# Five engines' stage lists of a four-block graph-network kernel, drawn anew

## The chip, the cores and the metric

The kernel runs on one core of a Trainium2 chip. The metric is the time of one execution on the device in microseconds (us). The engines are TensorE (PE in the profile, with PEld for its weight loads), VectorE (DVE), ScalarE (ACT), GpSimd (POOL) and SyncE (SP), which issues most of the transfers. TensorE's granted clock has two levels in this profile, 2.4 GHz (1.00) and 1.2 GHz (0.50).

## The reference

The input `x` is 16 graphs x 512 nodes x 128 features. Four blocks follow, each `x = layernorm(x + block(x))`, with one 512x512 adjacency matrix `adj`:

```
block 0: h = relu(x Wl + adj (x Wn) + b1); h = relu(h Wl' + adj (h Wn') + b2); (x + h) / 2
block 1: h = x Wfc + b; 8 times: h += dt * (alpha/2 (adj h - h) + h w_eff - h + x)
block 2: x scaled by row sums of adj and of softmax(relu(v1 v2)), 7 copies, times W
block 3: attention over 256 edges (4 heads): gather both ends, leaky_relu, softmax by segment,
         weighted sum, scatter, times W_out
```

All arithmetic counts as float32. The kernel keeps that precision by splitting each operand into a high part (fp32r) and a low part (what the high one lacks) and adding three products.

## The kernel before

**Groups.** The 16 graphs are four groups of 4 graphs. Group 0 and 2 use the buffers and PSUM banks of stream 0, groups 1 and 3 those of stream 1 (4 banks each). A prologue `w` prepares what all groups share: the transposed adjacency `BTH`, powers of matrices for block 1 (stages `r2`, `r3`, `rt`, `pw0` to `pw2`, `sums`, `end`), weights, the softmax of block 2 (`soft`), the sorted edges of block 3 (`edges`, `one_hot`, `picked`).

**Stages of a group.** In order of the data:

- block 0: `x0` and `t0` split the input and its transpose, then `neigh1`, `conv1`, `triple`, `pair2`, `neigh2`, `norm.0`
- block 1: `split1`, `t1`, `step1`, `split2`, `step2`, `tz.b` and `lot.b` for b = 0 to 3, `giant1`, `split3`, `giant2`, `norm.1`
- block 2: `t2`, `l2.0` to `l2.3`, `norm.2`
- block 3: `x3` (x goes to DRAM and the rows of the edges' ends are gathered from it), `gather`, `qv`, `score`, `spread`, `wout`, `scatter`, `norm.3`, and the store

A stage has a part on each engine that takes part in it: in `lot.b` PE makes the products, ACT copies them out of PSUM, DVE subtracts to get the low part. `stats.i` is POOL's part of layernorm i (a power of -0.5, L636), `norm.i` the scaling by ACT (L919) and DVE (L1206, L1209). `split1` to `split3` are a copy by ACT (L687) and a subtraction by POOL (L613). In block 2 DVE adds the copies up (L1299 to L1304) and takes statistics (L1191). `awake.n` is n products whose result nobody reads.

**What sets the order.** `own_order` holds one list for each engine; an entry is group, stage and index (`1.l2.2`, `w.rt`). The function `run` emits each engine's instructions in the order of its list:

```
for name in own_order[engine].split():
    group, what, *index = name.split(".")
```

An engine executes its list strictly in order. Between the engines there are only semaphores: a stage waits for the values it needs, for the last reader of its PSUM bank and for buffers. So an entry whose values are late holds up all that stands behind it on its engine. The semaphores' targets follow from the data's order (`pe_order`, `act_order` and so on), not from `own_order`.

Lines that the texts below name: L1590 the first products of a stage with the adjacency, L1603 and L1604 the others, L1435 to L1445 the prologue's products with it, L1461 the transposes of `w.rt`, L1380 products of `conv1`, `pair2`, `lot`, `l2`, `qv`, `score`, `spread`, `wout`, `scatter`, L1580 and L1660 transposes, L1687 the products of `giant1` and `giant2`, L1028 and L1047 DVE's part of `w.r3` and `w.rt`, L1109 DVE's part of `w.sums`, L1163 low parts out of PSUM, L1215 `t0`, L1221 `neigh1`, L1256 `step1` and `step2`, L1310 DVE's part of `x3`, L1319 `qv`, L1328 to L1344 `score`, L662 the gathers from DRAM.

Of the kernel before, what the change touches and what calls it, by code (L numbers as in the profile page):

```python
# [34 lines left out]
def build_program(nc, t, out):  # L35
# [16 lines left out]
    with ctx:  # L52
# [281 lines left out]
        def w_numbered(steps):  # L334
# [43 lines left out]
            "scalar": """w.adj w.low w.lowt w.v 0.x0 w.rowsum w.lmat 0.t0 0.neigh1 w.pw0 w.r2 w.pw1 0.conv1 0.triple w.pw2
                w.rt 0.pair2 1.x0 0.norm.0 1.t0 0.split1 1.neigh1 0.t1 0.split2 1.conv1 1.triple
                w.end 0.tz.0 1.pair2 0.tz.1 0.lot.0 0.tz.2 w.weights 0.lot.1 0.tz.3 w.soft 0.lot.2  # L380
                1.norm.0 1.split1 0.lot.3 1.t1 0.split3 1.split2 0.norm.1 1.tz.0 0.t2 1.tz.1 1.lot.0
                1.tz.2 0.l2.0 0.l2.1 0.l2.2 0.l2.3 w.picked 1.lot.1 1.tz.3 0.norm.2 1.lot.2 1.lot.3
                0.gather 0.qv 1.split3 0.score 1.norm.1 0.wout 1.t2 1.l2.0 1.l2.1 0.norm.3 2.x0 2.t0
                1.l2.2 1.l2.3 2.neigh1 2.conv1 2.triple 2.pair2 1.norm.2 2.norm.0 2.split1 1.gather
                1.qv 1.score 1.wout 2.t1 2.split2 2.tz.0 2.tz.1 1.norm.3 3.x0 2.lot.0 2.tz.2 3.t0
                3.neigh1 3.conv1 3.triple 2.lot.1 3.pair2 2.tz.3 2.lot.2 2.lot.3 3.norm.0 3.split1
                2.split3 3.t1 3.split2 3.tz.0 3.tz.1 2.norm.1 3.lot.0 3.tz.2 2.t2 3.lot.1 3.tz.3
                3.lot.2 3.lot.3 2.l2.0 2.l2.1 2.l2.2 3.split3 2.l2.3 2.norm.2 3.norm.1 3.t2 3.l2.0
                3.l2.1 3.l2.2 3.l2.3 2.gather 3.norm.2 2.qv 2.score 2.wout 3.gather 3.qv 3.score
                3.wout 2.norm.3 3.norm.3""",  # L390
            "vector": """w.adj w.low w.chk w.w0 w.v w.lmat w.pw0 0.t0 0.neigh1 w.r2 w.pw1 w.pw2 w.r3 0.pair2 w.rt 0.neigh2
                0.norm.0 w.sums 1.t0 1.neigh1 0.step1 0.t1 0.step2 w.end 0.tz.0 1.pair2 0.tz.1
                0.lot.0 0.tz.2 w.weights 0.lot.1 0.tz.3 w.soft 1.neigh2 0.lot.2 1.norm.0 0.lot.3
                w.edges w.one_hot 1.step1 0.giant1 w.picked 1.t1 0.giant2 1.step2 0.norm.1 1.tz.0
                0.t2 1.tz.1 1.lot.0 1.tz.2 0.l2.0 0.l2.1 0.l2.2 0.l2.3 1.lot.1 1.tz.3 0.norm.2
                1.lot.2 1.lot.3 0.x3 1.giant1 0.gather 0.qv 0.score 1.giant2 0.spread 1.norm.1
                0.wout 1.t2 0.scatter 1.l2.0 1.l2.1 0.norm.3 2.t0 1.l2.2 2.neigh1 1.l2.3 2.pair2
# [1390 lines left out]
```

## Time and profile before

| | |
|---|---|
| time, median of 3 runs (lowest, highest) | 685.09 us (684.54, 687.49) |
| the profiled execution | 684.92 us |
| its span | 683.1 us |
| mean granted clock of TensorE | 0.93 |
| busy: PE, DVE, ACT, POOL | 572.6, 461.0, 341.0, 226.6 us |
| chain that ended last | PE 61%, DVE 24%, ACT 6%, POOL 4%, issue 3%, DMA 1% |
| DMA | 24.60 MB, mean 36 GB/s |

The profiled execution is 1.8 us longer than its span, which runs from the first to the last instruction, and lies 0.2 us from the median. Busy time says how long an engine had an instruction under way. The chain of waits is followed back from the last instruction and names at each step the engine that the next one waited for.

### The profile page before, as it was taken

How to read it: one execution, taken by the hardware profiler on the slowest of the kernel's cores; microseconds unless marked ns; L12 is line 12 of the kernel's file. 1: busy time of each engine (PE TensorE's matmuls, PEld its weight loads, DVE VectorE, ACT ScalarE, POOL GpSimd, SP SyncE). 2: the span in 40 equal slices, each digit the busy share in tenths (PEclk: the TensorE clock that was granted, in tenths of full speed). 3: DMA queues.
4: the chain of work that ended last, by engine and by line, in shares of the span. 5: the costliest groups of instructions: out<-in, count | busy, mean ns of one | idle time of the engine just before them, and what ended most of it. 6: DMA issues, size and time to landing. Idle time of an engine off the chain costs nothing.

```text
span 683.1 us, 9229 instructions
## 1 busy us (share of the span) xinstructions
PE 572.6 (84%) x2958; PEld 488.7 (72%) x2958; DVE 461.0 (67%) x1256; ACT 341.0 (50%) x805; POOL 226.6 (33%) x223
## 2 busy tenths in 40 slices
...
DMA packets 28549, 24.60 MB, mean 36 GB/s; under 512 B 3786, under 2 KB 22730, under 8 KB 28500
## 3 DMA queue, kind: packets, MB, share of 16 engines
...
## 4 chain that ended last, share of the span: by engine, by line
PE 61%; DVE 24%; ACT 6%; POOL 4%; issue 3%; DMA 1%; SPq 0%; ACTq 0%; DVEq 0%; POOLq 0%
PE bank L1380 32%; PE bank L1687 12%; DVE stats L1191 6%; PE bank L1604 5%; PE bank L1603 4%; PE bank L1580 2%; PE bank L1590 2%; ACT XF L919 2%; PE bank L1660 2%; POOL small L636 2%; DVE XF L1284 1%; ACT ZH L687 1%; DVE XF L1243 1%; DVE XF L1238 1%; POOL ZL L613 1%
## 5 line engine op out<-in xcount | busy, mean ns | idle before, releaser
L613 POOL TENSOR_TENSOR ZL<-XF,ZH 128x512 fp32r<-128x512 f32 x64 | 82.7, 1326 | 150.8 <-ACT ZH L687 150.8
L636 POOL TENSOR_TENSOR small<-small,minus_half 128x8 f32<-128x8 f32 x32 | 54.9, 1716 | 201.7 <-DVE small L1184 201.7
L919 ACT ACTIVATE XF<-XF,small 128x128 f32<-128x128 f32 x128 | 52.1, 485 | 81.6 <-POOL small L638 54.4
L687 ACT ACTIVATE ZH<-bank 128x128 fp32r<-128x128 f32 (+1 forms) x112 | 35.3, 321 | 97.4 <-PE bank L1380 96.8
L1163 DVE TENSOR_TENSOR ZL<-bank,ZH 128x128 fp32r<-128x128 f32 (+1 forms) x112 | 37.9, 346 | 68.1 <-ACT XF L687 59.2
L1380 PE MATMUL bank<-QH,YR 128*128 128x384 f32 x256 | 75.9, 337 | 0.0
L1604 PE MATMUL bank<-ZL,BTH 128*128 128x512 f32 x192 | 71.3, 402 | 0.0
L1603 PE MATMUL bank<-ZH,BTH 128*128 128x512 f32 x144 | 58.4, 406 | 1.4 <-POOL ZL L613 1.1
L1191 DVE BATCH_NORM_STATS2 stats<-XF 128x6 f32<-128x128 f32 x256 | 55.9, 281 | 2.2
L1687 PE MATMUL bank<-ZH,RH 128*128 128x512 f32 x128 | 51.1, 399 | 2.2 <-POOL ZL L613 1.7
L1687 PE MATMUL bank<-ZH,RL 128*128 128x512 f32 x128 | 50.7, 396 | 0.0
L1687 PE MATMUL bank<-ZL,RH 128*128 128x512 f32 x128 | 50.6, 396 | 0.0
L1380 PEld LDWEIGHTS bank<-QH,YR 128*128 128x128 f32 x256 | 47.3, 188 | 0.0
L1380 PE MATMUL bank<-VH,TH 128*128 128x384 f32 (+1 forms) x128 | 41.0, 320 | 7.2 <-ACT Z L687 6.3
L687 ACT ACTIVATE TH<-bank 128x512 fp32r<-128x512 f32 x48 | 25.5, 602 | 38.5 <-PE bank L1580 26.7
L687 ACT ACTIVATE ZH<-XF 128x512 fp32r<-128x512 f32 x64 | 37.5, 628 | 14.0 <-PE bank L1687 14.0
L1604 PEld LDWEIGHTS bank<-ZL,BTH 128*128 128x128 f32 x192 | 37.2, 194 | 8.9
L1380 PE MATMUL bank<-QL,YR 128*128 128x384 f32 x128 | 43.2, 337 | 0.0
L1380 PE MATMUL bank<-VL,TH 128*128 128x384 f32 (+1 forms) x128 | 40.4, 315 | 0.0
L1380 PE MATMUL bank<-VH,TL 128*128 128x384 f32 (+1 forms) x128 | 40.2, 314 | 0.0
L687 ACT ACTIVATE Y<-bank 128x256 f32<-128x256 f32 (+1 forms) x97 | 35.1, 419 | 9.6 <-PE bank L1380 6.3
L1603 PEld LDWEIGHTS bank<-ZH,BTH 128*128 128x128 f32 x144 | 27.8, 193 | 9.8 <-issue 2.3
...
## 6 DMA issues: line engine op xcount, KB each, us to landing
...
Z<-x_rows,ends_at POOLq DMA_INDIRECT x16, 3.6
...
```

What stands on the lines that cost most here:

```text
L613: g.tensor_tensor(lo, whole, raw(hi), ALU.subtract).then_inc(pool_done[s], 1)
L636: g.tensor_tensor(sm[:, 6, :], sm[:, 5, :], minus_half[:, :], ALU.pow).then_inc(pool_done[s], 1)
L687: return A.activation(out_, in_, ACT.Copy, **more)
L919: A.activation(to[s][:, a, b, :], src[s][:, a, b, :], ACT.Identity, bias=sm[:, 0, at_c:at_c + 1], scale=sm[:, 6, at_c:at_c + 1]).then_inc( ...
L1163: ins = (v.tensor_tensor(lo, part, raw(hi), ALU.subtract) if shift is None else v.scalar_tensor_tensor(lo, part, shift, raw(hi), ALU.add, ...
L1191: v.bn_stats(stats[s][:, a * GB + b, :], src[s][:, a, b, :]).then_inc(dve_done[s], 1)
L1380: last = T.matmul(out_, lhs_t, rhs, start=n == 0, stop=n == len(terms) - 1)
L1580: last = T.transpose(bank[s][b][:, block_of(a)], X[s][:, a, b, :], ident[:, :])
L1590: T.matmul(bank[s][a][:, :], *operands(a, 0, BTH, ZH), start=True, stop=False)
L1603: T.matmul(bank[s][a][:, :], *operands(a, m, BTH, ZH), start=False, stop=False)
L1604: last = T.matmul(bank[s][a][:, :], *operands(a, m, BTH, ZL), start=False, stop=m == NB - 1)
L1687: last = T.matmul(bank[s][a][:, :], lhs_t, rhs, start=m == 0 and i == 0, stop=m == NB - 1 and i == 2)
```

## The change

All five lists but that of SyncE are drawn anew: the same entries in another order, no instruction more or fewer. The list of SyncE is unchanged. Two lines of TensorE's list as they were and as they are:

```
-            "tensor": """w.adj w.low w.chk w.v 0.neigh1 w.pw0 w.r2 w.pw1 0.conv1 w.pw2 w.r3 w.rt 0.pair2 0.neigh2 1.neigh1
+            "tensor": """w.adj w.low w.chk w.v 0.neigh1 w.pw0 w.r2 0.conv1 w.pw1 w.pw2 0.pair2 0.neigh2 w.r3 w.rt 1.neigh1
```

The places where entries change sides, from front to end of the program:

- Place A, prologue: `w.r3` and `w.rt` now stand behind `0.pair2` and `0.neigh2` (PE, DVE), `0.conv1` ahead of `w.pw1`. On ACT `1.x0` and `1.t0` stand ahead of `0.norm.0` and behind `w.rt`; on POOL `w.sv` ahead of `0.x0`, and `1.x0` behind `0.stats.0`.
- Place B: `1.pair2`, which stood between `0.tz.0` and `0.tz.1`, now stands between `0.tz.3` and `w.soft` (PE, ACT, DVE).
- `w.one_hot` behind `1.step1` (DVE), `w.edges` ahead of `1.split1` (POOL), `w.picked` ahead of `1.split2` instead of behind `0.l2.3` (ACT).
- Place C: `0.l2.0` to `0.l2.2` ahead of `1.lot.0` instead of behind `1.tz.2` (PE, ACT, DVE); `1.giant1` behind `0.qv` (DVE).
- Place D, where the groups of turn 1 begin: `1.l2.2` ahead of `2.x0`, and `1.l2.3` ahead of `2.t0` (ACT); `1.l2.2` ahead of `0.norm.3` and `2.t0` (DVE); `2.awake.5` ahead of `1.gather` (PE).
- Place E: `2.t2`, `2.l2.0`, `2.l2.1` and `2.l2.2` are spread between `3.tz.1` and `3.lot.2` instead of standing behind `3.tz.2` and `3.lot.3`; `2.norm.1` ahead of `3.tz.0` (ACT, DVE).
- Place F, the end: `2.gather` between `3.l2.1` and `3.l2.2`, `2.qv` ahead of `3.norm.2` (ACT, DVE).

Place A on DVE, before. `small` holds the layernorm's figures, `L1206` is `0.norm.0`, `L1109` is `w.sums`, `L1215` is `1.t0`:

```order
L1180 SCALAR_TENSOR_TENSOR small<-small 128x8
L1183 TENSOR_SCALAR small<-small 128x8
L1184 TENSOR_SCALAR small<-small 128x8
L1206 TENSOR_SCALAR XF<-XF,small 128x128 x8
L1109 SCALAR_TENSOR_TENSOR SV<-FJV,SV 128x128 x7
L1109 SCALAR_TENSOR_TENSOR SV<-XF,SV 128x128 x21
```

And now:

```order
L1184 TENSOR_SCALAR small<-small 128x8
L1028 SCALAR_TENSOR_TENSOR L__56<-bank_0,cols,L__56 128x512
L1028 SCALAR_TENSOR_TENSOR L__56<-bank_1,cols,L__56 128x512
L1028 SCALAR_TENSOR_TENSOR L__56<-bank_2,cols,L__56 128x512
L1028 SCALAR_TENSOR_TENSOR L__56<-bank_3,cols,L__56 128x512
L1047 TENSOR_TENSOR RL<-bank_0,RH 128x4x128
L1047 TENSOR_TENSOR RL<-bank_1,RH 128x4x128
L1047 TENSOR_TENSOR RL<-bank_2,RH 128x4x128
L1047 TENSOR_TENSOR RL<-bank_3,RH 128x4x128
L1206 TENSOR_SCALAR XF<-XF,small 128x128 x8
L1109 SCALAR_TENSOR_TENSOR SV<-FJV,SV 128x128 x7
```

`w.r3` (L1028) and `w.rt` (L1047) have come in between the statistics of `0.neigh2` and `0.norm.0`.

Place D on ACT, before. `Z_52<-bank` are the copies of `1.l2.2`, `ZH<-XF` is `2.x0`, `TH<-XT_54` is `2.t0`, `L919` is `0.norm.3`:

```order
L919 ACTIVATE XF<-XF,small 128x128 x8
L687 ACTIVATE ZH<-XF 128x512 x4
L687 ACTIVATE TH<-XT_54 128x512 x4
L687 ACTIVATE Z_52<-bank_0 128x3x128
L687 ACTIVATE Z_52<-bank_1 128x2x128
```

And now:

```order
L919 ACTIVATE XF<-XF,small 128x128 x8
L687 ACTIVATE Z_52<-bank_0 128x3x128
L687 ACTIVATE Z_52<-bank_1 128x2x128
L687 ACTIVATE Z_52<-bank_2 128x3x128
L687 ACTIVATE Z_52<-bank_3 128x2x128
L687 ACTIVATE Z_52<-bank_0 128x3x128
L687 ACTIVATE Z_52<-bank_1 128x2x128
L687 ACTIVATE Z_52<-bank_2 128x3x128
L687 ACTIVATE Z_52<-bank_3 128x2x128
L687 ACTIVATE ZH<-XF 128x512 x4
L687 ACTIVATE Y<-bank_0 128x3x128
```

The eight copies of `1.l2.2` have come ahead of the splits of the next group's input, and those of `1.l2.3` (`Y<-bank`) ahead of the second split.

Place F on DVE, before. `L1163 TL<-bank` is `2.gather`, `L1209` is `3.norm.2`, `L1319` is `2.qv`, `L1328` begins `2.score`:

```order
L1184 TENSOR_SCALAR small<-small 128x8
L1163 TENSOR_TENSOR TL<-bank_0,TH 128x512
L1163 TENSOR_TENSOR TL<-bank_1,TH 128x512
L1163 TENSOR_TENSOR TL<-bank_2,TH 128x512
L1163 TENSOR_TENSOR TL<-bank_3,TH 128x512
L1209 TENSOR_SCALAR XF<-XF,small 128x128 x8
L1319 SCALAR_TENSOR_TENSOR Y<-Y 128x256 x4
L1328 SCALAR_TENSOR_TENSOR XF<-edge,bank_0 16x256
```

And now:

```order
L1183 TENSOR_SCALAR small<-small 128x8
L1184 TENSOR_SCALAR small<-small 128x8
L1319 SCALAR_TENSOR_TENSOR Y<-Y 128x256 x4
L1209 TENSOR_SCALAR XF<-XF,small 128x128 x8
L1328 SCALAR_TENSOR_TENSOR XF<-edge,bank_0 16x256
L1331 SCALAR_TENSOR_TENSOR XF<-edge,XF 16x256
```

The four rows of `2.gather` have gone ahead of the sums of `3.l2.2` (18 rows further up), and `2.qv` ahead of `3.norm.2`.

## Rows read from the trace of the kernel before

**Rows 1.** The page: span and busy time of the engines.

```profile
span 683.1 us, 9229 instructions
PE 572.6 (84%) x2958; PEld 488.7 (72%) x2958; DVE 461.0 (67%) x1256; ACT 341.0 (50%) x805; POOL 226.6 (33%) x223
```

**Rows 2.** Windows: stretch, its length, busy time by engine, granted clock, DMA.

```profile
core 0: us, PE busy (x) PEld busy (x) DVE busy (x) ACT busy (x) POOL busy (x), PEclk, DMA share, GB/s
78.40:99.50 21.10, 13.32 (x55) 10.01 (x55) 19.46 (x47) 12.21 (x23) 10.55 (x11) 0.84 0.00 0
...
142.20:159.10 16.90, 15.35 (x47) 9.41 (x46) 9.47 (x30) 7.55 (x18) 0.00 (x0) 0.80 0.05 8
...
319.40:357.20 37.80, 28.34 (x154) 24.91 (x152) 34.80 (x77) 27.05 (x61) 22.79 (x18) 0.91 0.15 44
```

**Rows 3.** Timeline, place A: start, length, engine, line, tiles [idle before <-releaser].

```profile
63.27 1.17 PE L1590 MATMUL bank<-ZH,BTH 128*128 128x512 f32 x4 [1.09 <-DVE ZL L1163]
85.67 2.05 PE L1590 MATMUL bank<-ZH,BTH 128*128 128x512 f32 x4 [7.23 <-POOL ZL L613]
97.25 2.54 PE L1580 MATMUL bank<-ident,XF 128*128 128x128 f32 x16 [0.52 <-DVE XF L1256]
...
82.35 9.16 DVE L1109 SCALAR_TENSOR_TENSOR SV<-XF,SV 128x128 f32<-128x128 f32 x21
...
83.42 0.62 ACT L687 ACTIVATE ZH<-XF 128x512 fp32r<-128x512 f32 x1
...
84.12 5.26 POOL L613 TENSOR_TENSOR ZL<-XF,ZH 128x512 fp32r<-128x512 f32 x4 [4.36 <-ACT ZH L687]
```

**Rows 4.** Timeline of PE at place B: `w.soft` and the first products of `1.neigh2`.

```profile
143.54 3.22 PE L1380 MATMUL bank<-late 10*128 10x512 f32 x6 [0.71 <-ACT late L687]
147.47 2.07 PE L1380 MATMUL bank<-late 10*128 10x512 f32 x2 [0.71 <-DVE cols L1146]
149.47 2.08 PE L1590 MATMUL bank<-ZH,BTH 128*128 128x512 f32 x4
```

**Rows 5.** Timeline of ACT at `w.picked` and of PE at `1.tz.3`.

```profile
244.34 1.28 ACT L748 ACT_TABLE_LOAD   x1
...
251.27 1.09 PE L1660 MATMUL bank<-ident,XF 128*128 128x128 f32 x8 [1.15 <-DVE ZL L1163]
```

**Rows 6.** Timeline of DVE, ACT and PE at place D.

```profile
320.51 0.75 DVE L1304 SCALAR_TENSOR_TENSOR XF<-Z,cols 128x512 f32<-128x512 f32 x1
...
324.18 1.64 DVE L1304 SCALAR_TENSOR_TENSOR XF<-Y,cols 128x512 f32<-128x512 f32 x1
...
342.99 1.04 DVE L1299 SCALAR_TENSOR_TENSOR Y<-Y,cols 128x512 f32<-128x512 f32 x1
...
322.99 2.18 ACT L687 ACTIVATE ZH<-XF 128x512 fp32r<-128x512 f32 x4
...
327.67 0.69 PE L1380 MATMUL bank<-VH,TH 128*128 128x384 f32 x1 [6.34 <-ACT Z L687]
...
352.90 0.36 PE L1380 MATMUL bank<-w2H,TH 128*128 128x256 f32 x1 [1.11 <-DVE XF L1231]
```

**Rows 7.** Timeline of PE at place E, stage `3.tz.3`.

```profile
530.04 0.66 PE L1660 MATMUL bank<-ident,XF 128*128 128x128 f32 x4 [0.60 <-DVE ZL L1163]
```

**Rows 8.** Timeline of DVE, PE and POOL at place F.

```profile
614.65 2.48 DVE L1163 TENSOR_TENSOR TL<-bank,TH 128x512 fp32r<-128x512 f32 x4
617.04 2.13 DVE L1209 TENSOR_SCALAR XF<-XF,small 128x128 f32<-128x128 f32 x8
...
624.42 0.68 DVE L1328 TENSOR_TENSOR_SCAN XF<-edge,bank 16x256 f32<-16x256 f32 x1 [2.60 <-PE bank L1380]
...
634.57 1.28 DVE L1310 TENSOR_TENSOR Z<-Z 128x512 f32<-128x512 f32 x2
...
615.48 0.55 PE L1380 MATMUL bank<-TH,gH 128*128 128x256 f32 x1 [5.72 <-DVE TL L1163]
...
626.19 0.95 POOL L662 DMA_INDIRECT Z<-x_rows,ends_at  x1 [0.30 <-issue]
```

More of the change, by code:

```diff
@@ L378, in build_program @@
[L378 to L397, printed above, removed]
+            "tensor": """w.adj w.low w.chk w.v 0.neigh1 w.pw0 w.r2 0.conv1 w.pw1 w.pw2 0.pair2 0.neigh2 w.r3 w.rt 1.neigh1
+                0.step1 1.awake.7 0.t1 1.conv1 0.step2 w.end 0.tz.0 0.tz.1 0.lot.0 0.tz.2 w.weights
+                0.lot.1 0.tz.3 1.pair2 w.soft 1.neigh2 0.lot.2 0.lot.3 1.step1 w.edges 0.giant1 1.t1
+                0.awake.4 w.picked 0.giant2 1.step2 1.tz.0 0.t2 1.tz.1 0.l2.0 0.l2.1 0.l2.2 1.lot.0
+                1.tz.2 0.l2.3 1.lot.1 1.tz.3 1.lot.2 1.lot.3 1.giant1 0.gather 0.qv 0.score 1.giant2
+                0.spread 0.wout 1.t2 0.scatter 1.l2.0 1.l2.1 1.l2.2 1.l2.3 2.neigh1 2.conv1 2.pair2
+                2.neigh2 2.awake.5 1.gather 1.qv 1.score 2.step1 1.spread 1.wout 2.t1 1.scatter
+                2.step2 2.tz.0 2.tz.1 2.lot.0 2.tz.2 3.neigh1 3.conv1 2.lot.1 3.pair2 2.tz.3 2.lot.2
+                3.neigh2 2.lot.3 2.giant1 3.step1 3.t1 2.giant2 3.step2 3.tz.0 3.tz.1 2.t2 3.lot.0
+                3.tz.2 2.l2.0 3.lot.1 2.l2.1 3.tz.3 2.l2.2 3.lot.2 3.lot.3 3.giant1 2.l2.3 3.giant2
+                3.t2 3.l2.0 3.l2.1 2.gather 3.l2.2 3.l2.3 2.qv 2.score 2.spread 2.wout 3.gather 3.qv
+                2.scatter 3.score 3.spread 3.wout 3.scatter""",
```

43 lines of the change are left out of this document (26 added, 17 removed).

## The prediction

> **What bounds the kernel now.** I read the page first, then a table of windows, then the timelines of each engine around PE's idle stretches, and put the stages' names to the rows by counting instructions along the lists. PE is busy for 84% of the span and DVE for 67% [rows 1]; the chain of waits gives them 61% and 24%. So in most of the program PE simply works through its list, and re-ordering that work gives nothing. The lists can give or take time only where PE waits, or where it works at half clock. The reader is to see in the windows that such places are few and that DVE fills them: from 78.4 to 99.5 DVE is busy for 19.46 of 21.10 us while PE has 13.32, from 319.4 to 357.2 DVE has 34.80 of 37.80 us against PE's 28.34 [rows 2]. The windows' mean clocks 0.84, 0.80 and 0.91 are in each case 6.8 us at 1.2 GHz (21.10 x 0.16 x 2, and so on) [rows 2]: TensorE falls to the lower level some microseconds after it has run out of dense work, and what it does in that time counts double. I go through the places in the order of the program; minus is a gain.
>
> **Place A, to `0.t1`: -1.3.** Before, PE idles 7.23 us ahead of `0.step1` at 85.67, and waits for POOL's low parts of `0.split1` [rows 3], whose inputs hang on `0.norm.0`. Moving `w.r3` and `w.rt` (9.6 us of PE) behind `0.neigh2` brings `0.neigh2` forward, but not by 9.6: `0.pair2` must wait for ACT's `0.conv1` and `0.triple` and then runs at DVE's pace, so I put its start at 55.4 instead of 63.27 [rows 3]. DVE ends its statistics 14.1 us after that start, as before, at 69.5; now `w.r3` and `w.rt` stand there ahead of `0.norm.0`, and `w.rt` must wait for transposes: DVE's `0.norm.0` ends at 77.9 against 80.8. Behind it stands `w.sums`, whose larger part takes 9.16 us [rows 3] because 21 small sums run beside POOL; one more POOL subtraction beside them costs 0.8. So DVE reaches `0.step1` at 94.3 instead of 96.4, -2.1, and PE's `0.t1` at 97.25 waits for exactly that [rows 3]. PE's own path: `1.x0` is now late on ACT, POOL's low parts of it come at 79.5, `1.neigh1` ends at 85.0 and `0.step1` at 92.8, instead of 95.1, if the clock is full. But PE has only scraps to do from 71 to 79.5, and the 6.8 us of lower clock may now lie on `1.neigh1` and cost up to 3.1. Bounds -2.1 and +0.4; I take -1.3, the nearer to DVE's path. ACT begins `0.split1` at about 82 instead of 83.42 and POOL at 82.5 instead of 84.12 [rows 3], so neither is late.
>
> **Place B, to the end of `1.neigh2`: +1.1.** `1.pair2` covered the latency of `0.tz.0` (PE to ACT to DVE to `0.lot.0`) and now covers nothing: `0.tz.1` has to wait for DVE's last `w.end` (0.3) and `0.lot.0` for `0.tz.0` (0.4). Nor does `w.soft` get shorter: it is a chain of PE, ACT and DVE that takes 5.93 us from 143.54 to 149.47 with PE idle 0.71 twice [rows 4], and its first copy now stands on ACT behind the copies of `1.pair2`. Its last product takes 2.07 us at 1.2 GHz, as do the products of `1.neigh2` behind it [rows 4]; I expect the lower clock at the same place, since PE ends its dense work at about the same time. A and B together are then -0.2. Bounds for B: +1.5, and -2.0 if `1.neigh2` meets the full clock (9.6 us against 7.6).
>
> **Small moves between: 0.** `w.one_hot` is 2.7 us later, and so is the gather from the adjacency that it starts; it has some 4 us of slack before DVE's `w.picked`. `w.edges` on POOL fills idle time.
>
> **Place C, to `0.score`: -0.6.** `w.picked` needs a table load of 1.28 us on ACT [rows 5]. It stood ahead of the copies of `1.lot.1`, and PE waited 1.15 for `1.tz.3` [rows 5]. Now it stands ahead of `1.split2`, where POOL is busy with `0.split3` for longer than ACT is late. DVE's `0.l2.3` takes half of that gain back, as it now delays the low parts of `1.lot.1`. Bounds 0 and -1.2. The Trainium skill, page ScalarE: Activation LUTs, section What ACT_TABLE_LOAD costs, counts 2.66 us for a switch, a drain of 1.38 us behind the load included. The trace shows `w.picked` directly behind the load, so I use 1.28; by the page both the gain here and the delay of `1.split2` would be 1.4 larger, an estimate, and the latter would just begin to reach POOL.
>
> **Place D, to `2.neigh2`: -2.2.** PE idles 6.34 us in `1.l2.2` until 327.67, for a bank that ACT empties only after `0.norm.3`, `2.x0` (322.99, 2.18 us) and `2.t0`, as long again [rows 6]. With the copies of `1.l2.2` first, PE goes on at 323.5, and its clock need not fall. `1.l2.3` meets `2.x0` and ends at 330.9 instead of 334.9. But the place is DVE's: its stretch has no gap. It must still add up `1.l2.2`, and now does it beside POOL's `2.x0`. The sum at L1304 takes 0.75 alone and 1.64 beside POOL [rows 6]; three such sums cost +2.7, while `1.l2.1` saves the 2.9 that it lost to POOL before. `2.neigh1` on DVE, which waited for PE, ends at 340.3, so the sums of `1.l2.3` start 2.7 earlier than at 342.99 [rows 6]. They run again beside POOL, and `2.pair2`, where PE waited 1.11 for DVE at 352.90 [rows 6], comes 2.2 earlier. Bounds -3.5 (all of PE's 4.0 but DVE's rest) and -0.5. `2.awake.5` now stands in idle time; the rows do not show what it was worth behind `1.gather`, so 0, bounds 0 and +1.7.
>
> One rule speaks on this. The sums have two inputs in SBUF and slow down beside POOL [rows 6]. The page GPSIMD Engine Reference of the Trainium skill, section Specifications, lists the SBUF interfaces as shared with VectorE, with contention for VectorE instructions that have two SBUF inputs. By it every one of `1.l2.2`'s sums and the small statistics would pay; I price three of four, and by the page D would come to about -1.0, an estimate.
>
> **Place E, to `3.giant1`: -1.1.** PE is without a gap here but for waits on the ends of `lot` and `tz`, as the 0.60 at 530.04 [rows 7]. With `2.t2` and `2.l2` spread between them each wait has cover: the 0.6 there and some 0.5 ahead of `3.lot.0`. DVE's `2.l2.1` ends just in time (541.4) for the third chunk of `3.lot.2` (543.2). Bounds -1.5 and 0.
>
> **Place F, the end: -2.7.** DVE's list sets the time. `2.qv` on PE waits 5.72 us for `2.gather`'s low parts and then runs at half clock (0.55 for the first product) [rows 8]; `2.score` on DVE waits 2.60 more at 624.42 [rows 8]. Now the 2.48 us of `2.gather` [rows 8] come before `3.l2.2`, the sum of DVE's work stays, and `2.qv` on PE is over at 613.5, 3.6 before DVE ends `3.l2.3` at 617.1. DVE then has `2.qv` (1.4) and `3.norm.2` (2.13) [rows 8], during which PE's `2.score` (2.4) runs: DVE starts `2.score` at 621.0, -3.4. `3.norm.2` ends 1.5 later than before, and with it the last gather, issued at 626.19, goes to 627.7; DVE's sum of the gathered rows moves from 634.57 to 631.2 [rows 8], so the transfer keeps 3.5 us. I take off 0.7 for the chance that PE, idle from 613.5, computes `2.score` at 1.2 GHz. Bounds -0.5 and -4.5.
>
> **Sum.** -1.3 + 1.1 - 0.6 - 2.2 - 1.1 - 2.7 = -6.8. The durations are from the profiled execution, 684.9 us (span 683.1 and 1.8 around it), 0.2 from the median: 678.1 us.
>
> **Rivals.**
> - *Gains swallowed* (chance 0.22): the clock's lower stretches and DVE eat A and D, as each has one gap to close and a fuller DVE behind it. For it speaks that DVE has 1.6 us free in A and 3.0 in D [rows 2]; against it that DVE waited for PE in both. A and B +0.4, D -0.5, C, E and F together -2: 682.8.
> - *Contention* (0.10): sums of `1.l2.2`, `1.l2.3` and `w.sums` all meet POOL; 4 more sums of 0.9 us [rows 6] and small ones. D comes to +0.8 and A to -0.5: 681.9.
> - *Slower* (0.10), by the granted clock alone: each lower stretch of 6.8 us that falls on dense products costs up to 3.4. The moved idle times put one on `1.neigh1` and `0.step1`, one on `1.gather` to `1.qv` behind the moved `awake`, and one on `2.score` and after. One reduces the gain, two undo it, and from three on the kernel is slower. For it: the windows at A, B and D each hold such a stretch now [rows 2]; against it: those are there already, and only a further one costs. Price 3 x 3.4 - 6.8 = +3.4, 688.3.
> - The forecast (0.58): 674 to 681.5.
>
> **Range and chances.** The forecast's own range is 674 to 681.5; with the first two rivals, and a little of the bounds of D and F below, 8 in 10 lie in 672 to 684. About 0.5% (3.4 us) is what a measurement tells from no change. Faster than 681.7: the forecast and a part of the second and third case, 0.68. Within 0.5%: 0.23. Slower than 688.5: 0.09.
>
> **What would show it.** A: PE's idle time ahead of `0.step1` gone, a smaller one ahead of `1.neigh1`, `0.t1` at about 95.9. B: PE waits ahead of `0.lot.0`, `w.soft` as long as before. C: the table load at about 200, `1.tz.3` waits 0.6. D: no wait over 2.5 us in `1.l2.2`, sums of `1.l2.2` at 1.65 us, `2.neigh2` at about 354.3 (357.3 less A to D). F: `2.qv` at full clock, DVE's wait ahead of `2.score` under 1 us. The prediction is wrong if `0.neigh2` is not brought forward, if DVE's chain in D is as long as before, or if the gathers of `3.x3` land too late.

## The result, and the profile after

The changed kernel takes 682.46 us (median of 10 runs, 680.25 to 684.08) against 686.25 of the kernel before on the same chips (10 runs, 684.54 to 687.49): ratio 0.9946, 95% interval 0.9932 to 0.9960. That is 3.8 us less (0.54%), where 6.8 us (1.0%) were forecast. The sign was right, the size was not, and 682.46 lies above the forecast's own range of 674 to 681.5.

The profiled execution took 680.82 us. The page of the changed kernel, answering [rows 1]:

```profile
span 679.0 us, 9229 instructions
PE 576.0 (85%) x2958; PEld 486.1 (72%) x2958; DVE 463.8 (68%) x1256; ACT 340.8 (50%) x805; POOL 228.2 (34%) x223
```

The span fell by 4.1 us, but PE is busy for 3.4 us more and DVE for 2.8 more, with the same instructions. Idle time was removed, and something less than half of it was spent again on slower instructions. The windows of the changed kernel, the first three answering [rows 2] and the last one at the end of the program, say where:

```profile
core 0: us, PE busy (x) PEld busy (x) DVE busy (x) ACT busy (x) POOL busy (x), PEclk, DMA share, GB/s
75.60:97.00 21.40, 19.92 (x72) 15.32 (x73) 21.15 (x47) 12.07 (x24) 11.15 (x9) 0.86 0.00 1
143.00:159.40 16.40, 15.60 (x47) 9.16 (x47) 9.93 (x34) 7.45 (x18) 0.00 (x0) 0.79 0.05 10
319.00:356.40 37.40, 29.60 (x155) 24.41 (x153) 36.91 (x77) 26.95 (x61) 23.90 (x18) 0.95 0.16 48
614.20:634.70 20.50, 12.93 (x40) 8.31 (x41) 13.28 (x30) 3.62 (x10) 6.40 (x6) 0.50 0.32 103
```

In the first and the third window DVE is now busy all the time (21.15 of 21.40, 36.91 of 37.40 us), with the same number of instructions as before (47 and 77) and 1.7 and 2.1 us more of time in them. And from 614.2 to 634.7 TensorE runs at its lower level (1.2 GHz) without a break.

**Place by place.** The executions differ by up to 2 us in their first microseconds, whatever the kernel: the end of `w.r2` comes 0.2 to 2.0 us later than in the profile of before. So I time everything from the end of `w.r2` on. Each number below is by how much a place became longer than in the kernel before: A to the start of `0.t1`, B to the end of `1.neigh2`, C to `0.score`, D to `2.neigh2`, E to `3.giant1`, F to DVE's start of `2.score`, and the rest to the end of `3.norm.3`, all read from the timelines. Each row is one execution. Some matmul records are missing from the traces, and starts are uncertain by 0.1 to 0.2 us for it.

```
                  A     B     C     D     E     F   rest   sum
forecast        -1.3  +1.1  -0.6  -2.2  -1.1  -2.7    0   -6.8
changed         -0.5  +0.5  -0.5  -0.5  -1.8  -1.5   0.0  -4.3
d_undone        -0.5  +0.8  -0.4  +0.2  -0.4  -1.7  -0.9  -2.9
d_nopool        +1.0  +1.6  -1.0  -2.1  -1.9  -1.3  -0.1  -3.8
d_l23_first     -0.5  +0.5  -0.5  +4.5  -0.1  -1.3   0.0  +2.6
x0_early        +1.0  +0.4  -0.3  -0.6  -1.7  -1.5   0.0  -2.7
ab_undone        0.0  +0.5  -0.4  -0.5  -1.8  -1.2  -0.1  -3.5
ef_only          0.0  -0.1  -0.3  +0.1  -1.8  -0.7  -0.6  -3.4
pair2_back      -0.5 +10.2  -0.3  -0.4  -1.8  -1.2  -0.1  +5.9
b_undone        -0.5  +0.5  -0.4  -0.5  -1.7  -1.2   0.0  -3.8
a_nopool        -3.5  +0.8  -0.7  -0.5  -1.7  -1.2  -0.1  -6.9
a_norm_first    -2.3  +0.2  -0.3  -0.5  -1.7  -0.8  -0.6  -6.0
f_awake1        -0.5  +0.5  -0.4  -0.5  -1.9  -3.5  -0.7  -7.0
f_awake2        -0.5  +0.8  -0.6  -0.5  -1.8  -3.3  -1.2  -7.1
best_end        -0.5  +0.8  -0.6  -0.4  -1.9  -3.3  -2.3  -8.2
best_all        -0.6  +0.8  -0.5  -0.8  +0.5  -3.6  -4.9  -9.1
best_both       -1.3  +0.9  -0.8  +1.2  -1.6  -3.6  -2.5  -7.7
```

The second line against the first is the case: A, D and F lack 0.8, 1.7 and 1.2 us, B and E came out better by 0.6 and 0.7. The rest of the table is from the experiments. It also shows how far one execution can be trusted: of nine kernels with the changed lists in A, eight have -0.5 there and one, `d_nopool`, has +1.0; the columns B, E and F differ by 0.9 to 1.8 us between kernels with the same lists there, where the lower stretches of the clock fall otherwise. The kernel before took 685.8 to 686.3 us beside the experiments, so two of them are best compared by their ratios to it. In the rows of the experiments the line numbers are higher by up to 3 (L1165 for L1163), as their lists are set in more lines.

### The profile page after: what moved, and what is told of

Same layout as the page of the kernel before. It is cut to its first block, busy times and chain, and to the rows that moved or that the text cites. A ratio compares the mean times of both kernels' runs of the same rounds, so it can differ in the third digit from the quotient of the medians.

```text
span 679.0 us, 9229 instructions
## 1 busy us (share of the span) xinstructions
PE 576.0 (85%) x2958; PEld 486.1 (72%) x2958; DVE 463.8 (68%) x1256; ACT 340.8 (50%) x805; POOL 228.2 (34%) x223
## 4 chain that ended last, share of the span: by engine, by line
PE 57%; DVE 30%; ACT 6%; issue 3%; POOL 2%; DMA 1%; SPq 0%; ACTq 0%; DVEq 0%; POOLq 0%
PE bank L1380 29%; PE bank L1687 12%; DVE stats L1191 6%; PE bank L1604 4%; PE bank L1603 3%; PE bank L1580 2%; ACT ZH L687 2%; DVE SV L1109 2%; PE bank L1660 1%; DVE XF L1284 1%; DVE XF L1360 1%; PE bank L1590 1%; DVE XF L1304 1%; POOL ZL L613 1%; PE bank L1445 1%
## 5 line engine op out<-in xcount | busy, mean ns | idle before, releaser
L919 ACT ACTIVATE XF<-XF,small 128x128 f32<-128x128 f32 x128 | 52.2, 485 | 77.5 <-POOL small L638 63.8
L1163 DVE TENSOR_TENSOR ZL<-bank,ZH 128x128 fp32r<-128x128 f32 (+1 forms) x112 | 37.4, 344 | 68.4 <-ACT XF L687 58.3
```

The costliest lines, as they stand in the source:

```text
L919: A.activation(to[s][:, a, b, :], src[s][:, a, b, :], ACT.Identity, bias=sm[:, 0, at_c:at_c + 1], scale=sm[:, 6, at_c:at_c + 1]).then_inc( ...
L1163: ins = (v.tensor_tensor(lo, part, raw(hi), ALU.subtract) if shift is None else v.scalar_tensor_tensor(lo, part, shift, raw(hi), ALU.add, ...
```

## The experiments

**D: what the sums lose.** DVE at place D in the changed kernel, answering the sums in [rows 6]:

```profile
326.58 0.75 DVE L1299 SCALAR_TENSOR_TENSOR Z<-Z,cols 128x512 f32<-128x512 f32 x1
327.25 1.81 DVE L1300 SCALAR_TENSOR_TENSOR Z<-Z,cols 128x512 f32<-128x512 f32 x1
...
340.22 0.84 DVE L1299 SCALAR_TENSOR_TENSOR Y<-Y,cols 128x512 f32<-128x512 f32 x1
340.99 1.77 DVE L1300 SCALAR_TENSOR_TENSOR Y<-Y,cols 128x512 f32<-128x512 f32 x1
...
347.35 1.24 DVE L1176 TENSOR_TENSOR small<-stats 128x8 f32<-128x8 f32 x1
```

Three sums of 0.75 us take 1.7 to 1.8 as soon as POOL works, and three operations of 0.17 on 8 numbers take 1.15 to 1.24. `1.l2.3` as a whole takes 11.0 us on DVE; before, it took 9.1. The first experiment takes POOL's work away from beside it.

```diff
 def neigh1(turn, s):   # and the same in conv1
+    n = N // 8 if (turn, s) == (1, 0) else N
-    low_part(s, ZL[s][:, :, b, :], y4(s, b), ZH[s][:, :, b, :])
+    low_part(s, ZL[s][:, :, b, 0:n // NB], y4(s, b)[:, :, 0:n // NB], ZH[s][:, :, b, 0:n // NB])
```

> The changed kernel, but in 2.neigh1 and 2.conv1 POOL subtracts only an eighth of each low part (the other seven eighths are left out, so these values are stale). Theory contention (the sums of 1.l2.3 are slow only because POOL works beside them): DVE's 1.l2.3 takes 4.7 us instead of 11.0, its sums 0.75 each instead of 1.7, DVE is ready for 2.pair2 about 6 us earlier, and PE's own chain (2.neigh1, 2.conv1, 2.pair2) takes over as the limit, so that 2.neigh2 comes 3 to 4 us earlier than in the changed kernel (352.5 to 353.5 instead of 356.4): about 679. Rival (the sums are slow by themselves or wait for ACT's copies): 1.l2.3 stays at 9 to 11 us and 2.neigh2 at 356.

Measured: 682.15 us (8 runs). DVE's `1.l2.3` takes 5.0 us:

```profile
343.87 0.81 DVE L1302 SCALAR_TENSOR_TENSOR Y<-Y,cols 128x512 f32<-128x512 f32 x1
344.61 0.81 DVE L1304 SCALAR_TENSOR_TENSOR Y<-Y,cols 128x512 f32<-128x512 f32 x1
...
352.33 0.42 DVE L1165 TENSOR_TENSOR ZL<-bank,ZH 128x256 fp32r<-128x256 f32 x1 [4.09 <-ACT ZH L689]
```

and then it waits 4.09 us: PE's chain is the next limit, as this theory had it. Place D comes to -2.1 instead of -0.5: 1.6 us less, where 3 to 4 were expected, so a part of the miss against 679 lies in D. The rest lies mainly in A and B, places before the edit, where this execution is 1.5 and 1.1 us longer than the changed kernel; what is known of that stands at the end. The run takes away two things at once: what DVE's sums ran beside, and most of POOL's own work, for which PE's `2.conv1` waits. So it doesn't show yet which of the two held place D.

```diff
 scalar   - ... 0.norm.3 1.l2.2 2.x0 1.l2.3 2.t0 2.neigh1
          + ... 0.norm.3 2.x0 2.t0 1.l2.2 1.l2.3 2.neigh1
 vector   - ... 1.l2.1 1.l2.2 0.norm.3 2.t0 2.neigh1
          + ... 1.l2.1 0.norm.3 2.t0 1.l2.2 2.neigh1
```

> The changed kernel with place D as it was before: ACT does 2.x0 and 2.t0 ahead of the copies of 1.l2.2, DVE 0.norm.3 and 2.t0 ahead of the sums of 1.l2.2. Theory (the place is worth only what the traces show between 0.score and 2.neigh2, 0.5 us): 0.5 us slower than the changed kernel, about 683.0, with the 6 us wait in PE's 1.l2.2 back. Rival (the place is worth the 2.2 us forecast and something else in the changed kernel took it back): 684.7. On DVE the time of 1.l2.3 goes back from 11.0 to 9.1 us.

Measured: 683.17 us (10 runs, ratio 0.9963, interval 0.9950 to 0.9975), 0.7 above the changed kernel by the medians and 1.2 by the ratios. D goes from -0.5 to +0.2 and `1.l2.3` back to 9.2 us on DVE. So the move is worth 0.7 us by the stages and not 2.2. The profiled execution also shows `1.qv` in 4.6 us instead of 3.1, as its clock was low from 383.6 to 387.0; that is in its column E, and no move of this run is there.

```diff
 vector   - 1.l2.2 0.norm.3 2.t0 2.neigh1 1.l2.3 2.pair2
          + 1.l2.2 1.l2.3 0.norm.3 2.t0 2.neigh1 2.pair2
```

> The changed kernel with DVE's sums of 1.l2.3 right behind those of 1.l2.2, ahead of 0.norm.3, 2.t0 and 2.neigh1. POOL has nothing to do there, so the sums take 4.7 us instead of 11.0. Theory 1 (DVE's amount of work, contention included, sets place D): DVE reaches 2.pair2 some 5 us earlier and 2.neigh2 comes 2 to 3 us earlier: 680. Theory 2 (there are two chains of nearly one length: DVE's sums beside POOL, and 2.t0, 2.neigh1 on DVE, then the low parts on ACT and POOL, then PE's 2.conv1 and 2.pair2): the second is now 4.7 us later at its start, POOL begins 2.neigh1 at 344 instead of 339.2, and 2.neigh2 comes 3 to 4.5 us later in spite of sums at full speed: 686.

Measured: 688.59 us (10 runs), theory 2, at a higher price than the 686 expected. The sums run free of POOL (4.9 us), D is 5.0 us longer than in the changed kernel (3 to 4.5 were expected) and E 1.7 longer, and the end is 6 us later. PE and DVE wait for the other chain:

```profile
345.76 0.77 PE L1382 MATMUL bank<-ZH,w1H 128*128 128x512 f32 x1 [6.00 <-POOL ZL L615]
...
356.72 0.42 DVE L1165 TENSOR_TENSOR ZL<-bank,ZH 128x256 fp32r<-128x256 f32 x1 [11.33 <-ACT ZH L689]
```

Where the two chains end in the changed kernel, its rows show:

```profile
337.82 2.47 DVE L1221 TENSOR_TENSOR Y<-bank,r_row 128x512 f32<-128x512 f32 x4
...
351.18 0.42 DVE L1163 TENSOR_TENSOR ZL<-bank,ZH 128x256 fp32r<-128x256 f32 x1
...
350.68 0.92 ACT L687 ACTIVATE ZH<-bank 128x256 fp32r<-128x256 f32 x3
...
339.24 6.38 POOL L613 TENSOR_TENSOR ZL<-Y,ZH 128x512 fp32r<-128x512 f32 x4 [5.63 <-ACT ZH L687]
345.58 5.50 POOL L613 TENSOR_TENSOR TL<-Y,TH 128x512 fp32r<-128x512 f32 x4
```

and in the kernel before:

```profile
337.81 0.68 DVE L1221 TENSOR_TENSOR Y<-bank,r_row 128x512 f32<-128x512 f32 x1
...
351.22 1.20 ACT L687 ACTIVATE ZH<-bank 128x256 fp32r<-128x256 f32 x4
...
339.23 2.61 POOL L613 TENSOR_TENSOR ZL<-Y,ZH 128x512 fp32r<-128x512 f32 x2 [9.78 <-ACT ZH L687]
```

DVE begins `2.neigh1` at 337.8 and POOL at 339.2 in both: before, DVE's `2.neigh1` waited for PE; now PE is ready 3.8 us earlier, but DVE has done the sums of `1.l2.2` first. So the end of POOL's work hardly moved (351.1 and 351.6), and `1.l2.3`, started 2.8 us earlier, spent 1.8 of them beside it.

But longer sums alone did not hold D. DVE's `2.pair2` (351.18) subtracts what ACT's `2.pair2` (350.68) copies. Where DVE plainly waits for this copy it starts 0.51 us after it: 351.82 and 352.33 in `d_nopool`, 356.21 and 356.72 in `d_l23_first`. In the changed kernel it starts 0.50 after it, so the copy came no earlier than the sums ended: with sums of 9.1 us instead of 11.0 `2.pair2` would have come at the same time. What brings the copy is the other chain, and POOL loses in it too. Beside DVE's sums its four low parts of `2.neigh1` take 6.38 us, against 4.99 in `d_l23_first` without them, and PE starts the four parts of `2.conv1` every 1.70 us behind them (340.66, 342.36, 344.06, 345.76) instead of every 1.40. PE begins `2.conv1` 1.5 us earlier than before (340.66 against 342.18), 0.9 of that is lost so, and ACT's copy is 0.54 earlier (350.68 against 351.22). That is D's -0.5. At POOL's full speed D would have come to about -1.4, an estimate from these rows: still not to -2.2, since DVE's `2.neigh1` started no earlier.

**A: the wait moved, and DVE met POOL.** Three rows of PE and one of DVE in the changed kernel, answering [rows 3]:

```profile
55.43 1.16 PE L1590 MATMUL bank<-ZH,BTH 128*128 128x512 f32 x4 [1.31 <-DVE ZL L1163]
...
75.56 2.05 PE L1590 MATMUL bank<-BTH,ZH 128*128 128x512 f32 x4 [2.71 <-ACT ZH L687]
...
96.91 0.63 PE L1580 MATMUL bank<-ident,XF 128*128 128x128 f32 x4 [0.64 <-DVE XF L1256]
...
75.28 5.22 DVE L1206 TENSOR_SCALAR XF<-XF,small 128x128 f32<-128x128 f32 x8
```

`0.neigh2` starts at 55.43, forecast 55.4. PE's 7.23 us ahead of `0.step1` are gone, and 2.71 stand ahead of `1.neigh1`, which then takes 10.5 us instead of 7.6 because the clock is low from 74.9 to 81.7; before, the lower stretch lay on `0.step1`, which now takes 7.6 us instead of 9.5. But `0.t1` still waits for DVE, which is late by its `0.norm.0`: 5.22 us for 8 instructions. I first blamed the place of `1.x0`.

```diff
 scalar   - 0.pair2 w.pw1 w.pw2 w.rt 1.x0 1.t0 0.norm.0
          + 0.pair2 w.pw1 w.pw2 1.x0 w.rt 1.t0 0.norm.0
 gpsimd   - 0.conv1 0.stats.0 1.x0 0.split1
          + 0.conv1 1.x0 0.stats.0 0.split1
```

> The changed kernel with 1.x0 on ACT ahead of w.rt and on POOL ahead of 0.stats.0. Theory contention (DVE's 0.norm.0 takes 5.2 us instead of 3.6 because POOL's 1.x0 runs beside it, and PE waits 2.7 ahead of 1.neigh1 for it): 0.norm.0 back at 3.6, 1.neigh1 right behind w.rt, and 0.t1 1.5 us earlier than in the changed kernel, at 95.4: 681.0. Rival (w.sums and its contention with 0.split1 set the place, or 0.stats.0 is late): 0.t1 within 0.4 of 96.9, 682.5.

Measured: 683.62 us (10 runs, ratio 0.9968), slower by 1.2, where the theory had 1.5 less and the rival no change. `1.x0` did not get early:

```profile
72.13 2.19 ACT L689 ACTIVATE ZH<-XF 128x512 fp32r<-128x512 f32 x4 [14.92 <-PE bank L1447]
```

It writes a buffer that PE's `w.r3` reads, and `w.r3` now stands behind `0.neigh2`. So the move of `w.r3` itself holds `1.x0` back; that is why PE's wait could only move from one stage to the other. POOL then did `0.stats.0` after `1.x0`, and DVE waited 2.76 us for it.

```diff
 all lists up to 1.neigh2 (ACT: w.soft, POOL: w.weights): those of the kernel before
```

> The changed kernel with all lists up to 1.neigh2 as they were before. Theory (A -0.5 and B +0.5 cancel: w.r3 behind 0.neigh2 holds the buffer that 1.x0 needs, so PE's wait only goes from ahead of 0.step1 to ahead of 1.neigh1): within 0.7 us of the changed kernel, 682.5, with PE's wait of 7 us ahead of 0.step1 back. Rival (A is a real gain of 1.3 and its price lies elsewhere): 683.8.

Measured: 682.97 us (10 runs, ratio 0.9952, interval 0.9933 to 0.9970), 0.5 above the changed kernel. A and B together are worth about 0.5 us, which these intervals do not tell from nothing.

```diff
 def x0(turn, s):
+    n = D // 8 if (turn, s) == (0, 1) else D
-    low_part(s, ZL[s][:, a, :, :], X[s][:, a, :, :], ZH[s][:, a, :, :])
+    low_part(s, ZL[s][:, a, :, 0:n], X[s][:, a, :, 0:n], ZH[s][:, a, :, 0:n])
```

> The changed kernel, but in 1.x0 POOL subtracts only an eighth of each low part (the rest is left out, these values are stale). Theory (A lacks 1.6 us because POOL's 1.x0 now runs beside DVE's 0.norm.0, which takes 5.2 us instead of 3.6): 0.norm.0 takes 3.3 to 3.6 us, and PE's 0.t1 starts 1.5 us earlier against w.r2 than in the changed kernel (57.0 behind the end of w.r2 instead of 58.5). Rival (0.norm.0 waits for ACT's or POOL's results and not for the memory): it stays at 5 us.

Measured: 679.72 us (2 runs); `0.norm.0` takes 2.14 us, and A comes to -3.5 instead of -0.5. More than the 1.5 that I expected: before, the 3.6 us of this stage held a wait of 1.4 and only 2.2 of work, so its real loss beside POOL is 3.1. What this run leaves out could hide another cause, so the next one changes the order alone.

```diff
 vector   - 0.pair2 0.neigh2 w.r3 w.rt 0.norm.0 w.sums
          + 0.pair2 0.neigh2 w.r3 0.norm.0 w.rt w.sums
```

> The changed kernel with DVE's 0.norm.0 ahead of its w.rt instead of behind it; nothing else. Theory (A lacks what 0.norm.0 loses beside POOL's 1.x0, 3.1 us by the run that left most of 1.x0 out): 0.norm.0 takes 2.1 us right behind w.r3 and ends before POOL starts, w.sums begins 3 us earlier, and 0.t1 starts 2 to 3 us earlier against w.r2 than in the changed kernel; PE's own 1.neigh1 and 0.step1 may be the limit then. 680.0. Rival 1 (the contention only moves on to w.rt's low parts and to w.sums): 0.t1 less than 1 us earlier, 681.7. Rival 2 (PE's 1.neigh1 and 0.step1 end at 93.5 as in the changed kernel and hold 0.t1 there): 1 us earlier, 681.5.

Measured: 681.25 us (4 runs; ratio 0.9940). DVE in this kernel:

```profile
73.40 2.14 DVE L1208 TENSOR_SCALAR XF<-XF,small 128x128 f32<-128x128 f32 x8
75.45 2.48 DVE L1049 TENSOR_TENSOR RL<-bank,RH 128x512 fp32r<-128x512 f32 x4
77.84 3.69 DVE L1111 SCALAR_TENSOR_TENSOR SV<-FJV,SV 128x128 f32<-128x128 f32 x7
```

`0.norm.0` takes 2.14 us with all of POOL's work in place. Of the 3.1 us, 2.2 come back in the first seven sums of `w.sums` (3.69 us; 1.49 in the changed kernel), which now meet POOL in its stead, but A is -2.3: the order alone gives 1.8 us there. That it reaches the end is not shown: the median is 1.2 us lower than the changed kernel's, the ratio only by 0.4 (0.9940, interval 0.9922 to 0.9958, against 0.9946), and 680.0 was expected. With other moves in `best_both` the column A is -1.3.

**B: two moves that are one.**

```diff
 tensor, scalar, vector   - 0.tz.0 0.tz.1 ... 0.tz.3 1.pair2 w.soft
                          + 0.tz.0 1.pair2 0.tz.1 ... 0.tz.3 w.soft
```

> The changed kernel with 1.pair2 back between 0.tz.0 and 0.tz.1 on PE, ACT and DVE. Theory (B's cost of 0.5 is the cover that 1.pair2 gave to 0.tz.0 and 0.tz.1): PE's waits ahead of 0.tz.1 and 0.lot.0 go, 1.neigh2 ends 0.5 us earlier against 0.t1, and the end is within what can be told from the changed kernel: 682.0. Rival (B cost the 1.1 of the forecast): 681.4; rival (in this place 1.pair2 moves the lower stretch on 1.neigh2 and costs): 683.5.

Measured: 691.41 us (4 runs), 9 us slower, which nothing of mine had foreseen. POOL and PE in this kernel:

```profile
122.70 0.45 POOL L590 TENSOR_TENSOR late<-late,ident 128x128 f32<-128x128 f32 x1 [16.65 <-DMA late<-in_L_gnn_W_out]
...
124.39 4.93 POOL L615 TENSOR_TENSOR TL<-Y,TH 128x512 fp32r<-128x512 f32 x4
...
127.00 0.55 PE L1382 MATMUL bank<-w2H,TH 128*128 128x256 f32 x1 [8.24 <-POOL TL L615]
```

The change put `w.l2sum` ahead of `1.conv1` on POOL, and `w.l2sum` waits for a DMA until 122.70. `1.pair2` needs the low parts of `1.conv1`, so it could not stay at 118.5. My prediction did not name this swap at all. The last run puts both back:

```diff
 tensor, scalar, vector   as in the run before
 gpsimd   - 0.split2 w.l2sum 1.conv1 w.weights
          + 0.split2 1.conv1 w.l2sum w.weights
```

> The changed kernel with 1.pair2 back between 0.tz.0 and 0.tz.1 and, as it was before, POOL's 1.conv1 ahead of w.l2sum. Theory (the run before was 9 us slow because POOL's w.l2sum waits for a DMA until 122.7 and 1.conv1, whose low parts 1.pair2 needs, stood behind it; the two moves of the change are one, and together they cost 0.5): no wait of 8 us ahead of 1.pair2, 1.neigh2 ends 0.5 us earlier against 0.t1 than in the changed kernel, 682.0. Rival (the place costs the 1.1 of the forecast): 681.4. Rival (moving 1.pair2 by itself is what costs 9 us): 691.

Measured: 682.37 us (10 runs, ratio 0.9945), and B is +0.5 in both kernels. The ends of the place agree, but not the way there. Behind the start of `0.t1`, PE begins `1.neigh2` after 52.2 us in the kernel before, 52.7 here and 53.3 in the changed kernel, and then takes 9.8, 9.8 and 9.2 us for it. So with the two moves the start is 0.7 us later than here and 1.1 later than before, and 0.6 of it is won back in the changed kernel, where less of `1.neigh2` lies at the lower clock. Here and in `ab_undone` the lower stretch is longer (145.0 to 155.5 and 145.5 to 156.0) than before (147.0 to 154.0), and with it `w.soft` (7.8 us instead of 7.3); in `ef_only`, whose clock falls where it fell before, B is -0.1. So the +0.5 of these two kernels is the clock's, that of the changed kernel is the moves' less what the clock gave back, and the medians (682.37 and 682.46) show no price.

Besides this swap the lists hold four on DVE that the places above don't name: `0.t2` ahead of `1.tz.0`, `0.norm.2` ahead of `1.tz.3`, `2.tz.1` ahead of `1.norm.3`, and `2.tz.2` ahead of `3.t0` and `3.neigh1`. No run isolates them; the next one has none of them, and its column E is that of the changed kernel.

**E and F alone.**

```diff
 the kernel before, with the new lists from 3.tz.0 on (PE: from 2.t2 and 3.lot.0 on)
```

> The kernel before with places E and F of the change alone (from 3.tz.0 on the new lists, all ahead of it the old ones). Theory (E and F hold nearly all of the gain; A to D end at 0.7 to 0.8 us together): the end is 3.3 us earlier than before, ratio 0.9952, about 683.0. Rival (A to D are worth the 3.0 us of the forecast and are lost in a later wait): without them the gain is half, ratio 0.9975 or more, 684.5.

Measured: 682.01 us (10 runs, ratio 0.9952, interval 0.9938 to 0.9966). E and F hold the whole gain that can be told from noise; A to D come to -1.0 in the changed kernel against -0.3 here, 0.7 us by the stages and nothing measurable by the medians (682.46 and 682.01).

**F and the clock.** In the kernel before the lower stretch ended at 621.6 and the products of `2.score` began at 621.97: they ran at 2.4 GHz. The window of the stretch and the products:

```profile
614.70:621.60 6.90, 5.46 (x24) 5.20 (x24) 5.78 (x17) 3.18 (x10) 1.84 (x2) 0.51 0.41 152
...
621.97 1.89 PE L1380 MATMUL bank<-Y,a_pad 128*16 128x256 f32 x8 [1.02 <-ACT Y L687]
```

The change moved them 6.2 us forward, behind 6 us without work. `2.score` on PE and DVE in the changed kernel, and of [rows 8] the last gather:

```profile
615.74 3.57 PE L1380 MATMUL bank<-Y,a_pad 128*16 128x256 f32 x8 [6.01 <-DVE Y L1319]
619.25 1.03 PE L1380 MATMUL bank<-log_a,ones 1*16 1x256 f32 x2
626.30 3.78 PE L1380 MATMUL bank<-XF,head_of 16*128 16x256 f32 x8 [6.02 <-DVE XF L1344]
...
620.31 0.68 DVE L1328 TENSOR_TENSOR_SCAN XF<-edge,bank 16x256 f32<-16x256 f32 x1 [2.67 <-PE bank L1380]
...
625.62 0.95 POOL L662 DMA_INDIRECT Z<-x_rows,ends_at  x1 [0.30 <-issue]
```

The kernel has a stage `awake` of idle products, so the clock can be tested by giving PE something to do in that wait.

```diff
 tensor   - 3.l2.3 2.qv 2.score 2.spread
          + 3.l2.3 2.qv 2.awake.22 2.score 2.spread
```

> The changed kernel with 22 idle products (the kernel's own awake stage, some 5 us) in PE's wait ahead of 2.score. Theory clock (what F lacks to the forecast is 2.score at 1.2 GHz: 4.6 us for its products instead of 2.3): the granted clock stays full at 615.7, DVE starts 2.score 2.0 us earlier, at 618.3; end 2.0 us earlier or more if the next products meet the full clock too: 680.4. Rival (the clock falls in spite of them, or they overrun DVE's 2.qv): 2.score stays at 4.6 us, 682.5 to 683.5.

Measured: 680.00 us (4 runs), and in the profile:

```profile
612.39 5.30 PE L1561 MATMUL bank<-BTH 128*128 128x512 f32 x22 [0.75 <-ACT Y L690]
617.65 1.89 PE L1383 MATMUL bank<-Y,a_pad 128*16 128x256 f32 x8
619.47 0.60 PE L1383 MATMUL bank<-log_a,ones 1*16 1x256 f32 x2
```

The granted clock is 1.00 from 612.4 to 620.1, the products take 1.89 and 0.60 us instead of 3.57 and 1.03, and F is -3.5 instead of -1.5: 2.0 us, as this theory had it. The order of the lists is that of the changed kernel, so this is the price of the clock in F.

```diff
          + 3.l2.3 2.qv 2.awake.22 2.score 2.awake.22 2.spread
```

> The changed kernel with 22 idle products ahead of 2.score and 22 more ahead of 2.spread, where PE waits 6.0 us each. Theory clock: the lower stretch that began at 623 with the first 22 alone goes too, the products of 2.spread and 2.wout (3.78 us each at 1.2 GHz) take about half, the sums and low parts that follow each of them come closer together, and the end is 1.5 to 3 us earlier than with the first 22 alone: 677 to 678.5. Rival (2.spread and 2.wout are paced by DVE's 0.42 and ACT's 0.38 and not by the clock, or the lower stretch only comes later): 680.

Measured: 679.33 us (4 runs), only 0.7 less, which the intervals do not tell from nothing:

```profile
621.15 6.90 PE L1561 MATMUL bank<-BTH 128*128 128x512 f32 x22 [1.93 <-DVE XF L1337]
627.98 1.99 PE L1383 MATMUL bank<-XF,head_of 16*128 16x256 f32 x8
629.89 2.05 PE L1383 MATMUL bank<-w_out,Y 128*128 128x128 f32 x16
```

`2.spread` and `2.wout` did halve (1.99 us instead of 3.78), but the idle products had to wait for a bank until 621.15 and ended at 628.0, 2.8 us after DVE's `2.score` (625.2).

```diff
          + 2.qv 2.awake.22 2.score 2.awake.12 2.spread ... 3.score 3.awake.12 3.spread
```

> The changed kernel with 22 idle products ahead of 2.score, but only 12 ahead of 2.spread, and 12 ahead of 3.spread. Theory: of the 22 ahead of 2.spread in the run before, which started only at 621.15 and took 6.9 us, some 2.6 us stood in the way of 2.spread; 12 take 3 to 4 us and end before DVE is ready at 625.3. So 2.spread comes 2.5 us earlier than with 22, and 3.spread and 3.wout, 12.5 us long now, lose 2 us or more: 675.5 (2.5 less than 22 and 22 for the first, 1.5 to 2 for the second). Rival (fewer idle products do not keep the clock, or the clock does not matter at 3.spread): 678.5 to 680.

Measured: 677.80 us (4 runs, ratio 0.9878): 1.5 of the 4 us that I expected. `2.spread` is early, and then the sum of the gathered rows, on DVE, waits for their transfer:

```profile
627.64 0.68 DVE L1313 TENSOR_TENSOR Z<-Z 128x512 f32<-128x512 f32 x1
631.41 0.69 DVE L1313 TENSOR_TENSOR Z<-Z 128x512 f32<-128x512 f32 x1 [3.09 <-DMA Z<-x_rows,ends_at]
```

Behind this wait the transposes of `3.gather` also meet a lower stretch (3.53 us instead of 1.93). DVE ends `2.spread` at 627.72, 2.7 us earlier than in `f_awake2`, and `3.gather` at 637.21, 1.6 later: 4.3 us are lost between the two. The 12 products ahead of `3.spread` do pay: its products and those of `3.wout` take 1.99 and 2.05 us instead of 3.77 and 3.78.

```diff
          + 0.awake.9 1.neigh1 ... 0.awake.12 0.spread ... 2.awake.38 1.gather ... 3.awake.30 3.t2
```

> The kernel with 22, 12 and 12 idle products at the end, and more of them in PE's other long waits: 9 ahead of 1.neigh1, 12 ahead of 0.spread, 38 instead of 5 ahead of 1.gather, 30 ahead of 3.t2. Theory clock: 1.neigh1 takes 8 us instead of 10.5, 0.spread to 1.t2 1 to 1.5 less, 1.gather to 1.qv 1.4 less, 3.t2 1.5 less; where DVE sets the time behind them (1.neigh1, 3.t2) that gives little, so 2 to 4 us less than with the end alone: 672.5. Rival (DVE sets the time at each of these places, or the idle products overrun): the same time as with the end alone, or up to 2 us more.

Measured: 676.38 us (4 runs, 675.22 to 680.73, interval of the ratio 0.9829 to 0.9915): not told apart from the run before. The 9 products ahead of `1.neigh1` kept the clock full there, and A did not change (-0.6), since DVE sets it. The 38 ahead of `1.gather` moved the lower stretch from 368.5 to 376.1, onto `1.qv`, which took 5.4 us instead of 3.1: E is +0.5 instead of -1.8.

```diff
 best_end, with 0.norm.0 ahead of w.rt on DVE
```

> The kernel with 22, 12 and 12 idle products at the end, and 0.norm.0 ahead of w.rt on DVE. Theory: the two gains lie at different places and add, 677.8 less 2 to 3: 675.3. Rival (the beginning moves against the places where the clock is low, and the lower stretches fall otherwise at the end): 676.5 to 678.

Measured: 675.50 us (5 runs, 674.49 to 678.36), ratio 0.9846, interval 0.9829 to 0.9862: 10 us less than the kernel before and 7 less than the changed one. It is the fastest kernel here, and no change of order alone: it holds 46 idle products more. (Its profile is of the slowest of these runs, 678.36 us; its columns A and D are longer than those of `a_norm_first` and `best_end`.)

## Why the prediction missed, step by step

- **A, forecast -1.3, measured -0.5.** Right: `0.neigh2` at 55.4, the wait ahead of `0.step1` gone, a smaller one ahead of `1.neigh1`, DVE setting `0.t1` (at 96.9, forecast 95.9). The step that failed is "DVE's `0.norm.0` ends at 77.9 against 80.8": it ended at 80.5. 1.0 us of that is the sum of `w.r3`, a wait of 0.75 and `w.rt`, which I had too short; 1.6 is the stage itself, taken at its old 3.6 us, which held a wait that fell away and left 3.1 us of loss beside POOL. The 0.8 us that I added to `w.sums` did not come (10.8 us, 10.7 before).
- **B, +1.1, measured +0.5.** The waits are those forecast (0.30 and 0.34 us), and the start of `1.neigh2` is 1.1 us later, as forecast. The end is only 0.5 later, as `1.neigh2` took 9.2 us instead of 9.8: the forecast had taken the lower clock at the same place. The small size is luck of the clock. The swap on POOL that goes with the move was missed.
- **C, -0.6, measured -0.5.** Right, also in its steps: table load at 199.24 and PE's wait for `1.tz.3` 0.60.
- **D, -2.2, measured -0.5 (0.7 by undoing it).** PE went on at 323.25 and `1.l2.3` ended at 331.1, DVE's `2.neigh1` at 340.3, the three sums of `1.l2.2` cost 3.0: all within 0.3 us of the forecast. The step that failed is "They run again beside POOL, and `2.pair2` ... comes 2.2 earlier": it left `1.l2.3` at 9.1 us, and it took 11.0, since POOL's end did not move; and it left out the second chain, from DVE's `2.neigh1` (no earlier than before) over POOL's low parts, 6.38 us for four beside the sums, to ACT's copy, which came 0.54 us earlier and at the same moment as the end of the sums. The Trainium skill, page GPSIMD Engine Reference, section Specifications, had been weighed there, with an estimate of -1.0: nearer than mine.
- **E, -1.1, measured -1.8.** The waits of 0.70 and 0.60 are gone and PE's busy time fell by another 0.45. I counted the named waits only. `ef_only` has the same -1.8, so the moves from `3.tz.0` on give it.
- **F, -2.7, measured -1.5.** `2.qv` at full clock and over in time (609.7, forecast 613.5), the gather in time. The step that failed is the last: "I take off 0.7 for the chance that PE, idle from 613.5, computes `2.score` at 1.2 GHz". It did, and it cost 2.0. The text had PE idle from `2.qv` on and DVE's wait "under 1 us"; it was 2.67.
- **The rivals.** "Gains swallowed", 682.8, is where the median came out, with D at exactly its -0.5, but that is luck: it is 2.1 us less than 684.9, and the measured gain of 3.8 counts from 686.25. Its reason, DVE and the clock, holds for A, D and F, and its -2 for C, E and F is too small (-3.8). "Contention" named the mechanism of A and D, at too high a price. "Slower" did not happen: one more product group than before met the low clock, not three.
